# Two state rows per GpSimd product, and a fourth block of weighted states lent to GpSimd, in the scans of a two-layer decoder

### What does this kernel compute?

```python
E, NS = 512, 16                       # R = 64 in the first layer, 16 in the second

def ssm_scan(dt, Bm, Cm, x, A):
    def step(h, inp):
        dt_t, B_t, C_t, x_t = inp
        dA = jnp.exp(dt_t[..., None] * A)
        h = dA * h + (dt_t * x_t)[..., None] * B_t[:, None, :]
        y = jnp.einsum('ben,bn->be', h, C_t)
        return (h, y)
    ...

def mamba(h, inproj, convw, convb, xproj, dtw, dtb, Alog, Dp, outproj):
    xc, z = jnp.split(jnp.einsum('bld,ed->ble', h, inproj), 2, axis=-1)
    xc = jax.nn.silu(causal_conv(xc, convw, convb))
    xdbl = jnp.einsum('ble,fe->blf', xc, xproj)
    dt = jax.nn.softplus(jnp.einsum('blr,er->ble', xdbl[..., :R], dtw) + dtb)
    Bm, Cm = xdbl[..., R:R + NS], xdbl[..., R + NS:]
    y = ssm_scan(dt, Bm, Cm, xc, -jnp.exp(Alog)) + xc * Dp
    return jnp.einsum('ble,de->bld', y * jax.nn.silu(z), outproj)
```

### What does the change do?

Three things. GpSimd makes the terms of two units (n and n+1) in one operation over 128x2x512, into four `dbu` buffers in place of three; it may do so when scan i-3 is done, i being the first of the two. The units with i % 4 == 2 of the fourth block are lent too, 16 in a chunk, and GpSimd weighs a lent unit four units later instead of three, which for unit 62 is in the next chunk. To make room, `xd` (the projected rows) moves into the last row of `gate`, with a wait for its readers on each side. The load of the next chunk's rows waits for the lent products too, and so do the carried states.

```diff
-SCANS, TERMS, PRODUCTS = 4, 3, 4
-LENT = [i < 3 * NS and i % 4 == 2 for i in range(UNITS)]
+SCANS, TERMS, PRODUCTS = 4, 4, 4
+LENT = [i % 4 == 2 for i in range(UNITS)]
...
-        xd = s.sb("xd", [XD, CH])
+        xd = gate[0:XD, EB - 1, :]
...
                         sp.wait_ge(product_ready, own((g + 1) * UNITS - NS + n + 2))
+                        sp.wait_ge(product_lent, lent((g + 1) * UNITS - NS + n + 2))
...
                 if CHUNKS[g][2] and i == 0:
                     dve.wait_ge(kept, (g + 1) // 2 * (UNITS // 2))
+                    dve.wait_ge(kept_lent, (g + 1) // 2 * sum(LENT) - LENT[UNITS - 2])
+                if CHUNKS[g][2] and i == UNITS - 2:
                     dve.wait_ge(kept_lent, (g + 1) // 2 * sum(LENT))
...
+                if m == EB - 1:
+                    act.wait_ge(stored, 16 * min(g + 2, NC))
                 act.wait_ge(work_ready[w % 2], w // 2 + 1)
                 act.activation(gate[:, m, :], bank(w), ACT.Copy).then_inc(work_free[w % 2], 1)
...
-                act.activation(xd[:], bank(w)[0:XD], ACT.Copy).then_inc(work_free[w % 2], 1)
+                if g >= 2:
+                    act.wait_ge(y_ready, EB * (g - 1))
+                act.activation(xd, bank(w)[0:XD], ACT.Copy).then_inc(work_free[w % 2], 1)
...
-            def term(g, i):
+            def terms(g, i):
                 unit = g * UNITS + i
-                n = i % NS
+                n, at = i % NS, unit % TERMS
...
                 if unit >= TERMS:
-                    pool.wait_ge(scanned, unit - TERMS + 1)
-                pool.tensor_tensor(dbu[:, unit % TERMS, :], dx[:, g % 2, i // NS, :], bc[:, 2 * n, :], ALU.mult)\
-                    .then_inc(dbu_ready, 1)
+                    pool.wait_ge(scanned, unit - TERMS + 2)
+                pool.tensor_tensor(dbu[:, at:at + 2, :], dx[:, g % 2, i // NS, :].unsqueeze(1).to_broadcast([P, 2, CH]),
+                                   bc[:, 2 * n:2 * n + 3:2, :], ALU.mult).then_inc(dbu_ready, 2)
...
                 for i in range(UNITS):
-                    if i >= TERMS and LENT[i - TERMS]:
-                        weigh_lent(g * UNITS + i - TERMS)
-                    term(g, i)
+                    if i % 2 == 0:
+                        if (g or i >= 4) and LENT[(i - 4) % UNITS]:
+                            weigh_lent(g * UNITS + i - 4)
+                        terms(g, i)
...
+            if LENT[UNITS - 2]:
+                weigh_lent(NC * UNITS - 2)
```

### What does the profiler show before the change?

How to read it: one execution, slowest core, us unless ns; L and a number is a source line. 1 busy time by engine, 2 the same in 40 slices (tenths; PEclk the granted TensorE clock), 3 DMA queues, 4 the chain that set the end, 5 groups by cost and what they waited for, 6 DMA issues and landing times. The chain is left out here.

```text
span 3032.7 us, 26207 instructions
## 1 busy us (share of the span) xinstructions
PE 2482.6 (82%) x8028; PEld 1108.8 (37%) x8028; DVE 1918.3 (63%) x2572; ACT 1347.4 (44%) x2079; POOL 1532.9 (51%) x1352
## 2 busy tenths in 40 slices
PE   5789989899897788668888629999668899777978
PEld 1323333333332232223333428888423333222322
DVE  1699999999999833766663310010218999995234
ACT  4566565565664433215555212222045665643333
POOL 2699999999999711300000140000427999993110
PEclk8999999999999999869999769999678999999989
DMA  2230320312202000252220234444212202300000
GB/s 68 112 112 2 132 88 29 118 38 83 111 1 111 0 21 1 82 80 43 32 34 2 83 135 174 174 175 172 80 39 112 111 15 97 112 1 20 0 8 28
DMA packets 71249, 215.12 MB, mean 71 GB/s; under 512 B 13995, under 2 KB 39222, under 8 KB 52422
## 3 DMA queue, kind: packets, MB, share of 16 engines
q1 hardware_dynamic: 64436, 180.85, 18.2%
q10 hardware_dynamic: 3602, 24.22, 2.4%
q0 software_dynamic: 3072, 8.39, 0.8%
HBM read 187.80 MB, written 25.43 MB: 70 GB/s over the span
## 5 line engine op out<-in xcount | busy, mean ns | idle before, releaser
L775 POOL TENSOR_TENSOR s_dbu<-s_dx,s_bc 128x512 f32<-128x512 f32 x768 | 962.8, 1276 | 47.6 <-DVE s_psum L509 43.1
L436 PE MATMUL s_psum<-s_hc,ident 128*128 128x512 f32 x1536 | 832.1, 632 | 175.6 <-DVE s_hc L529 166.2
L664 ACT ACTIVATE s_psum<-s_dt,s_a_neg 128x512 f32<-128x512 f32 x768 | 521.7, 688 | 585.4 <-DVE s_hc L529 584.4
L436 PEld LDWEIGHTS s_psum<-s_hc,ident 128*128 128x128 f32 x1536 | 260.0, 193 | 686.6 <-DVE s_hc L529 494.0
L529 DVE TENSOR_TENSOR s_hc<-s_psum,s_bc 128x512 f32<-128x512 f32 x624 | 421.2, 675 | 0.3 <-issue 0.3
L509 DVE TENSOR_TENSOR_SCAN s_psum<-s_psum,s_state,s_dbu 128x512 f32<-128x512 f32 x312 | 396.0, 1281 | 18.5 <-ACT s_psum L664 12.7
L509 DVE TENSOR_TENSOR_SCAN s_psum<-s_psum,s_dbu 128x512 f32<-128x512 f32 x312 | 381.4, 1223 | 22.3 <-ACT s_psum L664 14.5
L1690 ACT ACTIVATE s_probs<-s_banks 128x512 f32<-128x512 f32 (+3 forms) x384 | 169.8, 493 | 205.3 <-PE s_banks L1513 162.6
L163 POOL TENSOR_TENSOR s_pair<-s_res 128x512 f32<-128x512 f32 x8 | 10.1, 1267 | 414.7 <-issue 403.7
L2081 POOL DMA_INDIRECT s_rows_in<-moe_out_rows,s_place x32 | 30.8, 963 | 363.6 <-DMA moe_out_rows<-s_ys 354.1
L2060 ACT ACTIVATE s_hidden<-s_banks,s_w 128x256 f32<-128x256 f32 x184 | 77.1, 470 | 307.5 <-PE s_banks L1883 307.5
(11 more groups left out here) (283 smaller groups left out, 3377.5 us busy)
## 6 DMA issues: line engine op xcount, KB each, us to landing
s_bc<-fwd_rows SPq DMA_DIRECT2D x64, 1024.0 KB, 4.7
s_bc<-m_rows SPq DMA_DIRECT2D x32, 1024.0 KB, 4.7
s_w<-in_moe_w SPq DMA_DIRECT2D x23, 1028.0 KB, 7.2
s_w<-in_moe_w ACTq DMA_DIRECT2D x23, 1024.0 KB, 5.5
qk_parts<-s_parts SPq DMA_DIRECT2D x48, 128.0 KB, 1.8
s_stack_q<-qk_parts SPq DMA_DIRECT2D x48, 128.0 KB, 5.0
s_stack_k<-qk_parts SPq DMA_DIRECT2D x48, 128.0 KB, 7.7
moe_in_rows<-s_zero SPq DMA_DIRECT2D x1, 5888.0 KB, 18.8
```

What stands on the lines that cost most here:

```text
L436: pe.matmul(psum[:, SCANS + block_no % 2, :], consts["ident"][:], hc[:, unit % PRODUCTS, :], start=(n == 0), stop=(n == NS - 1)).then_inc( ...
L664: act.activation(psum[:, unit % SCANS, :], dt[:, g % 2, i // NS, :], ACT.Exp, scale=a_neg[CHUNKS[g][0]][:, i:i + 1]).then_inc(decay_ready, 1)
L775: pool.tensor_tensor(dbu[:, unit % TERMS, :], dx[:, g % 2, i // NS, :], bc[:, 2 * n, :], ALU.mult)\
```

### How long did it take before?

| | busy us | share of the span |
|---|---|---|
| TensorE matmuls | 2482.6 | 82% |
| VectorE | 1918.3 | 63% |
| GpSimd | 1532.9 | 51% |
| ScalarE | 1347.4 | 44% |

### What was predicted before the run?

VectorE was taken to bound the inside of a chunk and GpSimd its boundary; 3034.8 us plus 27 for ten boundaries less 5 for two last chunks gave 3057 us, with 8 chances in 10 between 3024 and 3080.

### Did it help?

New time over old: 1.012, so slower.

The changed kernel takes 3072.24 us, the median of four runs (3065.38 to 3078.66), against 3035.65 us for the kernel before beside it: 36.6 us more, a ratio of 1.012 with an interval of 1.010 to 1.0139. The profiled execution took 3072.99 us.

What follows compares the result with a forecast made beforehand.

Steps and rivals of the forecast that it cites:

- saved time of VectorE that turns into waiting for terms: At a chunk boundary, the 2.4 us VectorE saves on four weighings was to become waiting for GpSimd's terms.
- the sum of 22 us: Whole kernel: +27 us at ten boundaries and -5 at the two last chunks, added to 3034.8 us.
- GpSimd bounds the passage between chunks, VectorE the rest of a chunk: Mamba stages: VectorE busy 37.62 of 38 us inside a chunk, GpSimd 24.00 of 24 us around its end.
- A pair costs 2.34 us: GpSimd's joined operation for two terms: two products of 1.24 us less one fixed cost of 0.14 us.
- A passage gets 2.7 us longer, ten of them 27 us: Last 16 units of a chunk and first 16 of the next: GpSimd's list grows from 62.0 to 64.7 us.
- the forecast's totals for GpSimd: GpSimd's work over 32 units around a chunk's end: 62.0 us before the change, 64.7 us after.
- 14 other products: GpSimd's work besides terms and weighings in the 32 boundary units, put at 17.4 us after the change.
- The two last chunks save 2.4 us each: Last chunks, without the other boundary work: VectorE still sets the pace and saves 2.4 us each, -5 in sum.
- Nothing changes elsewhere: Away from boundaries: pairs save nothing in mid-chunk, where GpSimd already waits, and the moved tile's waits are long met.
- The way to a faster kernel was a pair of about 2.0 us: GpSimd's boundary would fall to 59 us and the kernel to about 3010 us; faster by over 0.2% had chance 0.22.

### Why was the prediction right, and which of its terms were off?

The main cause: the change moves four weighings per chunk from VectorE to GpSimd in the fourth block, next to the sums and products of the chunk's end, where GpSimd has next to no room. With these weighings alone added to the kernel before it took 3075.0 us beside 3038.2 (ratio 1.012, 1.0103 to 1.0136), the same loss as the whole change, 3072.2 beside 3035.7. VectorE then waited 34.1 us for terms in the first Mamba, 36.7 us in the whole change, and 9.5 us before. With the weighings taken out again and all else of the change kept, it waited 6.4 us, the kernel took 3047.6 us beside 3038.2, and the scans of the Mambas took only 2.0 us more than before. The direction and the mechanism of the forecast, saved time of VectorE that turns into waiting for terms, were right; the sum of 22 us was 15 us short.

- **GpSimd bounds the passage between chunks, VectorE the rest of a chunk.** Half right: it holds after the change and not before it. Before, the two engines were nearly level with VectorE a little ahead. Over the sixteen units i = 52 to i = 3 of the next chunk GpSimd's list was 16 terms of 1.24 us and 7 other operations, 28.5 us, and VectorE's 16 scans of 1.19, 16 weighings of 0.59 and one sum, 29.1: the stretch took 29.5 to 30.0 us in the first Mamba. That is why pairs alone, which take 16 x 0.16 = 2.6 us off GpSimd's list of 32 units, shortened 32 units of a passage (i = 52 to i = 19) by only 0.2 us in mean. After, GpSimd has 8 pairs of 2.31, 4 weighings and the 7 others, 32.1 us, VectorE 26.7, and the stretch takes 31.5 to 32.8.
- **A pair costs 2.34 us.** Right: 2.31 us from start to start. The fixed part was read from a 128x1 copy (0.14 us to the next start); the pair saves 0.16 us.
- **A passage gets 2.7 us longer, ten of them 27 us.** The difference is near, both totals under it are too high, so that is luck in part. From the scan i = 48 to the scan i = 16 of the next chunk, the 32 units of the forecast, a passage took 59.2 us in mean before and 61.8 after, 2.6 more and 25.5 in sum (3.1 each where it is read from the skip operation behind i = 51 to the one behind i = 19); the forecast's totals for GpSimd were 62.0 and 64.7. The list had 14 other products; by the kernel one stands at i = 47 and 9 at i = 48 to 61, so 13 lie in these units, and GpSimd, which works a unit or two ahead, mostly started 12 of them and 30 or 31 terms in such a stretch of the first Mamba. VectorE's own list, 58.6, is near the 59.2 us. Beside the weighings, the pairs do give something back: a passage read from i = 51 to i = 19 grew by 4.5 us with the weighings alone and by 3.1 in the whole change. That a pair may start only when the second of its two buffers' old terms has been scanned, and so has less room, was left out of the forecast; no run measured that by itself.
- **The two last chunks save 2.4 us each.** Nearly: behind i = 51 they save 1.1 us each, and in the sixteen units before that 1.2 and 0.6, about 4 us of the 5. In the first Mamba 0.6 of the 1.2 is a shorter scaling operation (0.81 us for 1.40).
- **Nothing changes elsewhere.** This was the term that failed, and why the kernel came 15 us above the forecast of 22 us: +36.6 us, and 38.4 in the profiled runs. First, in the middle of the chunks, from the scan i = 16 to the scan i = 48, the first Mamba took 7.4 us more and the second 0.8. Most of that is VectorE's scaling of y, whose two large inputs are both in SBUF and which pairs hold up: its mean rose from 1208 to 1571 ns, 16 x 0.36 = 5.8 us in the first Mamba's trace; with pairs and no added weighings it was 1287 ns, so it depends on when the two meet. Second, behind the last scan of the second Mamba the granted clock was 0.83 where it was 1.00, and the stretch to its last sum 2.1 us longer. Third, the first scan of the first Mamba waits for two terms, 1.0 us. Last, 4.5 us of the profiled difference lie in stages whose program is the same (the middle ones took 1218.0 us for 1215.6, the last 267.8 for 265.3, and the first was 0.4 us shorter). In the run with pairs alone they were 6.0 us. The middle stages took between 1215 and 1223 us over six kernels that differ only in the Mambas; what sets that is open. The moved tile and the fourth term buffer were in the run with pairs alone, whose scans took 2.0 us more; no run measured either by itself.
- **The way to a faster kernel was a pair of about 2.0 us.** The pair stayed at 2.31. The other way to the same condition was tried: with ten of GpSimd's other operations per chunk cut to 16 columns, the changed kernel took 2999.6 us and the kernel before 3013.7. The same change is then 14.1 us faster, half of the 28 us that the weighings cost VectorE. So neither the pairs nor the later weighing outweighs what they bring; the place of the added weighings does.

The Trainium skill, page SBUF — State Buffer, section SBUF: two separate sides, says that VectorE and GpSimd share a port pair as an exclusive lock, held for a whole instruction, which a VectorE operation with two SBUF inputs needs too against a GpSimd operation that reads SBUF. The lengths in the traces agree: that operation took at most 1.80 us beside GpSimd operations of 1.27 us and 2.93 us beside pairs of 2.36 us, and in the case read it ended 0.59 us after the pair did. The same section of the Trainium skill says that whichever starts first gets the pair of ports; the rows do not show that order, as VectorE's operation is recorded 0.04 us before the pair and yet ends after it.

### What carries over to other kernels?

Before work is moved from one engine to another, add up both engines' lists stretch by stretch, over no more units than the buffers between them can bridge: here GpSimd had 4.9 to 7.4 us of idle time in each chunk with another behind it, but at most 1.6 us in the sixteen units where four weighings, 4.9 us, were put. Joining two operations saved 0.16 of 2.47 us here, and it shortened a stretch only where GpSimd bounded it; the longer operation also held up another engine for longer (VectorE's scaling took up to 2.93 us in place of 1.79). To find the stretch, take an operation that recurs at fixed places of the loop and compare its distances in the two traces.

### What did the runs show that was not expected?

VectorE's wait beside GpSimd shows as a longer operation and not as idle time: VectorE's scaling had 720 ns at the least and 2931 ns at the most for the same work, in the group of one line. The scans and weighings, with one input in PSUM, kept their means in every kernel (1222 to 1281 ns and 672 to 675 ns). And taking work off an engine that was only level with the other moved nothing: pairs alone freed GpSimd of 8 x 0.16 us in the sixteen units behind i = 51, and they stayed at 29.5 us, because VectorE's own list was 29.1.
